# A four-layer graph network on one core: the 128x64 row-end transposes as transpose instructions instead of fp32 products with the identity

## The chip, the cores and the metric

One core of one Trainium2 chip runs the whole program in one launch. The metric is the device time of that launch in microseconds. The engines named below are TensorE (PE; its weight loads are shown apart, as PEld), VectorE (DVE), ScalarE (ACT), GpSimd (POOL) and SyncE (SP), which issues the big transfers.

## The reference

`x` is 8192x64 and `adj` is 8192x8192, both fp32. Every layer adds its output to x and normalises each row (mean 0, variance 1).

```
# layer 0: h = tanh([x, t] @ W1 + b1);  XB = x @ B.T
x = layernorm(x + h @ W2 + b2 + adj @ XB - rowsum(adj) * XB)
# layer 1: Chebyshev, K = 3
T1 = adj @ x;  T2 = 2 adj @ T1 - x;  T3 = 2 adj @ T2 - T1
x = layernorm(x + x @ w[0] + T1 @ w[1] + T2 @ w[2] + T3 @ w[3] + bias)
# layer 2: z = [x, (adj @ x + x) / (rowsum(adj) + 1)] @ W + b;  z = relu(z)
x = layernorm(x + z / norm(z))
# layer 3: support = x @ weight; w = weights 0.5**(rank from the right) of the nonzeros of a row
x = layernorm(x + w @ support + bias)
```

## The kernel before

`adj` doesn't fit on the chip (256 MB), so it is streamed from memory. It is cut into 8x8 blocks of 1024x1024, and each block into four pieces ("pairs") of 1 MB, which land in seven buffers `raw`. SP issues one transfer per pair and waits until the pair seven places back has been used (line 438). The program has five sweeps over pairs, k = 1 to 5, and a last stage, which here is called stage 6.

- Sweep 1 (layer 0) takes all 64 blocks, sweeps 2 to 4 (the three products of layer 1) and sweep 5 (layer 2) each take 36: the work is ordered so that a block's rows and columns are used together. Groups named D and S use a pair with one operand of 64 features (`multiply_one`, line 945: eight fp32 records on PE, the two halves on tiles of 64 columns). Groups named P of sweeps 1 to 4 use it with two operands at once (`multiply_two`): ACT makes a high part `hi` of the pair (line 486), DVE a low part `lo` (line 670), and PE runs twelve products of 128 columns of weights by 512. All products of sweep 5 are `multiply_one`.
- At the end of a row of blocks (1024 rows of x) comes a chain of small steps on PE, ACT and DVE: `comb` (a product that mixes the features), `fin_a` and others (DVE), and so on. These steps stand in each engine's stream at a written place: `due(engine, c, step, k, r)` puts a step behind pair number c of that engine.
- Two of these steps transpose. `tp` turns the row's normalised x (`xr`, 8 tiles of 128 rows by 64 features) into features by rows, in PSUM; ACT copies it to `TT` (line 560), and PE multiplies it with a 64x64 matrix (`w02` after sweep 1, `l3w` after sweep 5, line 1077). `tpx` turns the same tiles of `O` for sweep 5; ACT copies them to `TX` (line 563). `tp` is done 8 times in sweep 1 (line 287), 10 pairs after the row's end, and 8 times in sweep 5 (lines 319 and 340), 14 pairs after it. The last of these (row 7) falls into stage 6 and writes to `PSF`, the others write to `PST`. `tpx` is done 8 times in sweep 5 (lines 304 and 326), two to four pairs ahead of the row's end. So there are 24 transposing steps with 8 tiles each. All go through one helper, `transpose` (lines 989 to 992).
- Stage 6 (layer 3) goes once more through all 64 blocks, as 512 chunks m of 128x1024. DVE counts nonzeros (`M`, line 685), PE turns them into ranks (`rank`, line 1097, four records), ACT turns ranks into weights (`Wf`, line 492), PE multiplies (`weigh`, line 1111, two records).

An fp32 product shows as two weight loads and two matmul records in the trace, an fp32r or bf16 product as one of each.

Of the kernel before, what the change touches and what calls it, by code (L numbers as in the profile page):

```python
# [44 lines left out]
def graph_layers(nc, at, x_cols, t_col, b_t, w1, w1_t, b1_c, w2, bias_rows, l1_w, l2_w, l3_w,  # L45
# [5 lines left out]
    P = 128  # L51
    D = x_cols.shape[0]
# [21 lines left out]
    def place(name, shape, dt, at_byte=None):  # L74
        size = 2 if dt == bf16 else 4
        for n in shape[1:]:
            size *= n
        off = (at_off[0] + 31) // 32 * 32 if at_byte is None else at_byte
        if at_byte is None:
            at_off[0] = off + size  # L80
        return nc.alloc_sbuf_tensor_at(name, shape, dt, offset=off), off
# [27 lines left out]
    eye, _ = place("eye", [P, P], f32)  # L109
# [308 lines left out]
    with nc.Block() as block:  # L418
# [493 lines left out]
        def _(pe):  # L912
            mm = nc.tensor.matmul
# [74 lines left out]

            def transpose(dst, src):
                for q in range(Q):  # L990
                    last = mm(dst[0:D, q * P:(q + 1) * P], src[:, q, :], eye[:], start=True, stop=True)  # L991
                return last

            def pst_free(what, r):
# [8 lines left out]
            def step(what, k, r):  # L1003
# [58 lines left out]
                elif what == "tp":  # L1062
                    pe.wait_ge(x_done, tps["tp", k, r])
                    if k == 1 and r:
                        pe.wait_ge(tt_done, r)
                    if (k, r) == (5, NB - 1):
                        pe.wait_ge(psf_free, psf_put["comb", k, r])
                        transpose(PSF_flat, xr).then_inc(tp_done, 1)
                    else:
                        if k == 5:  # L1070
                            pst_free(what, r)
                        transpose(PST, xr).then_inc(tp_done, 1)
                elif what in ("w02", "l3w"):
                    pe.wait_ge(tt_done, tps["tp", k, r])
                    pe.wait_ge(psf_free, psf_put[what, k, r] - 1)
                    for q in range(Q):
                        last = mm(PSF[:, q, 0:D], TT[:, q * P:(q + 1) * P], (w02 if what == "w02" else l3w_sb)[:],  # L1077
                                  start=True, stop=True)
                    last.then_inc(w_done, 1)
                elif what == "tpx":  # L1080
                    pe.wait_ge(v_done, v_count[4, I])
                    pst_free(what, r)
                    transpose(PST, O[:, gs(I), :]).then_inc(tpx_done, 1)
                elif what == "rows":
                    rows_out(r)
# [117 lines left out]
```

## Time and profile before

| | us |
|---|---|
| median of 3 runs | 2963.42 (2960.09 to 2966.81) |
| profiled execution | 2965.59 |
| its span | 2963.8 |
| DMA queue of the big transfers | 1143.02 MB, 96.6% of 16 engines |
| mean rate of all transfers | 387 GB/s |

The span is what the trace covers, from the first instruction to the last. A busy PE is not PE at its peak: matmuls are pipelined, and the record of one is as long as its latency. The pace of a series is read from its starts.

### The profile page before, as it was taken

To read this page: it belongs to the slowest core of one execution; us is meant where nothing else is said; L and a number is where in the kernel's file an instruction comes from. 1 tells how busy PE (TensorE), PEld (TensorE's weight loads), DVE (VectorE), ACT (ScalarE), POOL (GpSimd) and SP (SyncE) were. 2 spreads that over 40 slices of the span, in tenths; PEclk is the share of its full clock that TensorE was granted. 3 is DMA by queue.
4 is the path that set the end of the run, shared out by engine and by line. 5 is a ranking of instruction groups with operands and counts; after the bars stand their busy time and mean duration, and the time that the engine had idled before them with its cause. 6 is when DMAs were issued, how large, how long until landed. Compare 5 with 4: busy or idle time off the path is not lost.

```text
span 2963.8 us, 34147 instructions
## 1 busy us (share of the span) xinstructions
PE 2864.1 (97%) x13488; PEld 1818.4 (61%) x13488; DVE 1998.9 (67%) x2033; ACT 1622.5 (55%) x1215; POOL 13.2 (0%) x31
## 2 busy tenths in 40 slices
PE   7999999999999999999999999999888999999998
PEld 3356567776578875788846788654334555555554
DVE  2125365765678875788858888532117999999997
ACT  1125355653466653666625666311006888888887
POOL 0000000000000000000000000000000000000000
PEclk9999999999999999999999999999999999999999
DMA  9999999999999999999999999999999999999995
GB/s 350 416 419 394 400 390 393 377 398 384 421 406 365 371 382 422 410 372 371 371 410 400 365 366 365 399 421 422 421 421 402 372 391 387 387 385 381 385 381 222
DMA packets 158925, 1148.10 MB, mean 387 GB/s; under 512 B 18016, under 2 KB 18256, under 8 KB 19504
## 3 DMA queue, kind: packets, MB, share of 16 engines
q1 hardware_dynamic: 157312, 1143.02, 96.6%
q0 software_dynamic: 1088, 2.48, 0.2%
q8 instruction: 109, 1.79, 0.2%
q10 hardware_dynamic: 368, 0.43, 0.0%
q14 instruction: 48, 0.39, 0.0%
HBM read 1143.75 MB, written 2.10 MB: 387 GB/s over the span
## 4 chain that ended last, share of the span: by engine, by line
PE 79%; DMA 14%; DVE 5%; ACT 2%; issue 1%; ACTq 0%; DVEq 0%
PE ACC L968 24%; PE ACC L1097 15%; DMA raw<-in_at 14%; PE ACC L956 13%; PE ACC L975 12%; PE PSF L1111 4%; PE PST L1111 4%; DVE lo L670 3%; ACT hi L486 1%; PE PSF L1077 1%; PE PST L991 1%; PE PSF L1055 1%; PE PSF L1052 1%; PE PSF L1059 1%; PE PSF L1050 0%
## 5 line engine op out<-in xcount | busy, mean ns | idle before, releaser
L670 DVE TENSOR_TENSOR lo<-raw,hi 128x2048 fp32r<-128x2048 f32 x448 | 1022.5, 2291 | 361.1 <-ACT hi L486 359.6
L486 ACT CAST hi<-raw 128x2048 fp32r<-128x2048 f32 x448 | 856.8, 1913 | 554.8 <-PE ACC L968 337.7
L968 PE MATMUL ACC<-hi,T 128*128 128x512 f32 x3584 | 894.7, 392 | 11.9 <-ACT hi L486 11.9
L968 PEld LDWEIGHTS ACC<-hi,T 128*128 128x128 f32 x3584 | 671.2, 188 | 171.4 <-issue 31.5
L956 PE MATMUL ACC<-raw,XF 128*64 128x512 f32 x2816 | 647.9, 599 | 48.1 <-DMA raw<-in_at 46.2
L685 DVE SCALAR_TENSOR_TENSOR M<-raw,M 128x512 bf16<-128x512 f32 x1008 | 637.6, 686 | 42.0 <-PE ACC L1097 24.8
L492 ACT ACTIVATE Wf<-ACC,w_bias 128x1024 fp32r<-128x1024 f32 x512 | 568.9, 1115 | 131.1 <-PE ACC L1097 130.5
L1097 PE MATMUL ACC<-M,rank_b 128*128 128x512 bf16 x2032 | 529.3, 383 | 10.2 <-ACT Wf L492 6.7
L975 PE MATMUL ACC<-lo,T 128*128 128x512 f32 x1792 | 483.8, 392 | 14.7 <-DVE lo L670 14.4
L956 PEld LDWEIGHTS ACC<-raw,XF 128*64 128x64 f32 x2816 | 209.7, 137 | 421.2 <-issue 292.8
L975 PEld LDWEIGHTS ACC<-lo,T 128*128 128x128 f32 x1792 | 335.7, 188 | 94.8 <-DVE lo L670 25.7
L1097 PEld LDWEIGHTS ACC<-M,rank_b 128*128 128x128 bf16 x2032 | 159.0, 98 | 269.8 <-issue 137.5
L1111 PE MATMUL PST<-Wf,S 128*128 128x512 f32 x512 | 209.2, 489 | 0.0
L1111 PE MATMUL PSF<-Wf,S 128*128 128x512 f32 x512 | 208.7, 489 | 0.3 <-ACT Wf L492 0.3
L1111 PEld LDWEIGHTS PSF<-Wf,S 128*128 128x128 f32 x512 | 97.5, 191 | 37.6 <-ACT Wf L492 0.7
L1111 PEld LDWEIGHTS PST<-Wf,S 128*128 128x128 f32 x512 | 97.6, 191 | 37.0 <-issue 0.3
L848 DVE SCALAR_TENSOR_TENSOR S<-PSF,S 128x512 fp32r<-128x512 f32 x8 | 5.5, 691 | 121.5 <-ACT S L566 121.5
L560 ACT COPY TT<-PST 64x1024 f32<-64x1024 f32 x15 | 15.1, 1009 | 112.0 <-PE PST L991 112.0
L514 ACT COPY SV<-ACC 64x1024 f32<-64x1024 f32 (+1 forms) x32 | 32.2, 1006 | 79.4 <-PE ACC L956 79.3
L791 DVE TENSOR_TENSOR SV<-SV,ACC 64x1024 f32<-64x1024 f32 x28 | 34.1, 1218 | 51.6 <-PE ACC L956 51.4
L798 DVE TENSOR_TENSOR SV<-SV,ACC 64x1024 f32<-64x1024 f32 (+1 forms) x28 | 34.1, 1220 | 49.8 <-PE ACC L956 35.2
L956 PE MATMUL ACC<-raw,ST 128*64 128x512 f32 x256 | 58.1, 598 | 2.0 <-DMA raw<-in_at 2.0
(165 smaller groups left out, 1019.5 us busy)
## 6 DMA issues: line engine op xcount, KB each, us to landing
raw<-in_at SPq DMA_DIRECT2D x1088, 1024.0 KB, 7.3
SV<-in_x_cols SPq DMA_DIRECT2D x8, 256.0 KB, 19.3
out<-O POOLq DMA_DIRECT2D x7, 256.0 KB, 6.4
out<-O ACTq DMA_DIRECT2D x1, 256.0 KB, 2.0
w_sb<-in_w POOLq DMA_DIRECT2D x3, 64.0 KB, 9.5
bias<-in_bias_rows ACTq DMA_DIRECT2D x1, 128.0 KB, 9.6
l1w_sb<-in_l_w POOLq DMA_DIRECT2D x2, 64.0 KB, 8.4
rank_f<-in_rank_mats POOLq DMA_DIRECT2D x1, 128.0 KB, 9.9
```

The costliest lines, as they stand in the source:

```text
L486: nc.scalar.copy(hi[:, n % NH], raw[:, c % NR]).then_inc(hi_done, 1)
L492: nc.scalar.activation(Wf[:, m % NW, :], rank_banks[m % 2], ACT.Exp, scale=-LN2, bias=w_bias[:, 0:1]).then_inc(wt_done, 1)
L514: nc.scalar.copy(SV[part, cols(I)], ACC[acc_of[k, "D", r]][part, :]).then_inc(sv_act, 1)
L670: tt(lo[:, c % NR], raw[:, c % NR], hi[:, n % NH].bitcast(f32), ALU.subtract).then_inc(lo_done, 1)
L685: ins = stt(M[:, (m + 1) % Q, part], src, 0.0, M[:, m % Q, part], ALU.not_equal, ALU.add)
L791: tt(SV[u, cols(I)], SV[u, cols(I)], ACC[acc_of[k, "D", r]][u, :], ALU.add).then_inc(sv_dve, 1)
L798: tt(SV[part, cols(I)], SV[part, cols(I)], ACC[acc_of[k, "P", r]][part, :], ALU.add).then_inc(sv_dve, 1)
L956: ins = mm(acc[ph(s), part], w, raw[:, p.c % NR, s, part], start=p.opens, stop=p.closes)
L968: ins = mm(acc[:, part], w, hi[:, n % NH, s, part], start=p.opens and s == 0 and i == 0, stop=False)
L975: ins = mm(acc[:, part], ws[s][0], lo[:, p.c % NR, s, part], start=False, stop=p.closes and s == 1)
L1097: ins = mm(rank_banks[m % 2][:, part], rank_b[:, mat, :], M[:, slot, part], start=i < 2, stop=i >= len(terms) - 2)
L1111: ins = mm(out_acc[I % 2][:, part], S[:, g, :], Wf[:, m % NW, part], start=o == 0, stop=o == G - 1)
```

## The change

Every one of the eight products with the identity in a transposing step becomes a transpose instruction with the same output, the same input tile and the same identity. In both, the input tile of 128 rows by 64 features is what is loaded as weights, and the 128x128 identity `eye` is what is streamed. Nothing is moved, and all waits and signals are the same.

```diff
             def transpose(dst, src):
                 for q in range(Q):
-                    last = mm(dst[0:D, q * P:(q + 1) * P], src[:, q, :], eye[:], start=True, stop=True)
+                    last = nc.tensor.transpose(dst[0:D, q * P:(q + 1) * P], src[:, q, :], eye[:])
                 return last
```

## Rows read from the trace of the kernel before

**Rows 1.** The page's second part: transfer rate in 40 equal slices of 74 us.

```profile
GB/s 350 416 419 394 400 390 393 377 398 384 421 406 365 371 382 422 410 372 371 371 410 400 365 366 365 399 421 422 421 421 402 372 391 387 387 385 381 385 381 222
```

**Rows 2.** Line 991's instructions: durations ns min/median/max, first and last start.

```profile
L991 PE MATMUL PST<-eye,xr x240: 272/273/323, 129.7 to 2200.8; 128*64 128x128 f32 x120
L991 PEld LDWEIGHTS PST<-eye,O x128: 137/137/137, 1900.0 to 2230.5; 128*64 128x64 f32 x128
L991 PE MATMUL PSF<-eye,xr x16: 272/273/472, 2283.9 to 2285.8; 128*64 128x128 f32 x16
```

**Rows 3.** Stretches: us, busy us of PE, PEld, DVE, ACT, POOL, clock, DMA share, GB/s.

```profile
220.00:244.00 24.00, 24.00 (x129) 11.45 (x129) 3.29 (x4) 4.44 (x4) 0.00 (x0) 1.00 1.01 422
302.00:363.00 61.00, 60.21 (x282) 33.23 (x279) 18.85 (x13) 20.65 (x14) 0.00 (x0) 1.00 1.00 399
398.00:492.00 94.00, 94.00 (x455) 64.43 (x454) 53.79 (x37) 49.41 (x33) 0.00 (x0) 1.00 1.00 399
679.00:726.00 47.00, 46.73 (x232) 26.46 (x231) 25.83 (x29) 16.26 (x15) 0.00 (x0) 1.00 0.92 366
726.00:752.00 26.00, 23.42 (x128) 11.65 (x126) 6.78 (x10) 4.54 (x4) 0.00 (x0) 1.00 1.01 420
1900.00:2237.00 337.00, 310.07 (x1654) 150.38 (x1650) 71.31 (x118) 47.49 (x72) 0.00 (x0) 1.00 1.01 421
2286.00:2950.00 664.00, 661.38 (x3008) 347.61 (x3008) 618.32 (x986) 548.01 (x502) 3.84 (x7) 1.00 0.95 372
```

**Rows 4.** The chain that ended last, sweep 1: start us, us, what.

```profile
232.67 12.23 DMA raw<-in_at
302.13 1.63 PE PST L991 x15
351.73 11.45 DMA raw<-in_at
...
581.88 1.89 PE PST L991 x16
...
736.69 13.77 DMA raw<-in_at
```

**Rows 5.** Timeline of PE around one transposing step of sweep 1.

```profile
397.70 1.80 PE L991 MATMUL PST<-eye,xr 128*64 128x128 f32 x15
399.23 0.64 PE L956 MATMUL ACC<-raw,XF 128*64 128x512 f32 x1
399.34 0.27 PE L991 MATMUL PST<-eye,xr 128*64 128x128 f32 x1
399.44 3.00 PE L956 MATMUL ACC<-raw,XF 128*64 128x512 f32 x12
```

**Rows 6.** The chain that ended last: series of other products on PE.

```profile
675.90 1.81 PE ACC L968 x8
732.85 1.93 PE PSF L1077 x16
```

**Rows 7.** The chain that ended last, around the transposing step in stage 6.

```profile
2281.39 1.73 PE ACC L1097 x4
2283.12 0.85 PE PST L1111 x2
2283.98 2.07 PE PSF L991 x16
2286.05 0.97 PE ACC L1097 x4
...
2287.49 0.88 PE ACC L1097 x4
```

**Rows 8.** Two more stretches, columns as in rows 3.

```profile
2120.00:2140.00 20.00, 15.75 (x68) 4.62 (x69) 1.61 (x4) 0.83 (x2) 0.00 (x0) 1.00 1.01 421
2280.00:2300.00 20.00, 20.00 (x98) 11.66 (x96) 14.74 (x24) 13.51 (x15) 0.00 (x0) 0.91 0.88 340
```

## The prediction, made before the result was known

> **What bounds the kernel now.** I read the rates over the span first, then stretches, then the chain of waits around the 24 transposing steps. The rates [rows 1] have two levels: about 421 GB/s, and 365 to 400. Where they are at 421 the transfers themselves are the bound, since nothing in the span is faster for long; where they are lower, SP is held back by a buffer that PE has not yet given free. So PE time is worth something only in the lower slices, or just ahead of them.
>
> Where do the 24 steps stand? Sweep 5 runs from 1900 to 2237 us, and over these 337 us the rate is 421 with a DMA share of 1.01 [rows 3]. All eight `tpx` steps and seven of the eight `tp` steps of sweep 5 lie in it (line 991 has 128 records for `O` from 1900.0 to 2230.5 [rows 2]). These 15 steps are hidden: PE finishes them and then waits for the next pair anyway, as the stretch 2120 to 2140 shows, where PE is busy for 15.75 of 20 us [rows 8].
>
> The eight steps of sweep 1 begin near 130, 212.4, 302.0, 397.7, 492.2, 581.8, 678.6 and 725.8 us. In the chain, long DMA pieces stand at 232.67, 351.73 and 736.69 [rows 4], and none between 363 and 736: there the chain is nearly all PE. The rule I use: a microsecond saved on PE is kept if the DMA queue idles at least so long between the step and the next place where PE starves. From 220 to 244 the rate is 422, so what the step at 212.4 saves is lost before the starving place at 232.67; the same holds for the step at 130. From 302 to 363 the rate is 399, which is 61 x (1 - 399/421) = 3.2 us of idle queue; from 398 to 492 it is 94 x (1 - 399/421) = 4.9 us, and from 679 to 726 it is 47 x (1 - 366/421) = 6.1 us [rows 3]. The steps at 302.0, 397.7, 492.2, 581.8 and 678.6 are therefore worth what they save, if that is 1 to 3 us each. From 726 to 752 the rate is 420 again: the step at 725.8 is lost before the piece at 736.69.
>
> The 24th step (row 7 of sweep 5, to `PSF`) is in stage 6 at 2283.98 us, on the chain [rows 7]. From 2286 to 2950 PE is busy for 661.38 of 664 us and DVE for 618.32 [rows 3]; four records of 1097 and two of 1111 follow each other without a hole on PE every 1.34 us, so this stage is PE's, and a saving there is kept to the end. So 6 of 24 steps count.
>
> **What the change removes and adds.** A step now is 16 matmul records and 16 weight loads (240 + 128 + 16 = 384 records for 24 steps) [rows 2]. A record lasts 273 ns, but they overlap: in the step at 397.70 PE's next work that isn't the step's starts in stride at 399.44, so the step takes 1.74 us, or 0.109 us per record and 0.217 us per tile [rows 5]. Between groups P it takes 1.89 us (581.88 in the chain) [rows 4], and in stage 6 it takes 2.07 [rows 7], where the clock had fallen (below).
>
> After the change I expect one weight load and one matmul record per tile. The trace has no transpose instruction, so its pace is bounded. Lower end: a single-pass product of 512 columns has a pace of 1.81 / 8 = 0.226 us [rows 6], so 128 columns take 0.057 us. Upper end of a pipelined one: line 1077 loads weights and streams 64 columns in a record every 1.93 / 16 = 0.121 us [rows 6]; that pace can't be the streaming's, which is only half that of a record of line 991 at 0.109, so it is that of the load, of 128 columns there. Line 991 loads 64 columns. The nearest row is thus half of 0.121 for the load, 0.060, and 0.057 for the stream; if load and stream don't overlap fully it is up to the sum, 0.117. I take 0.08 us per tile, 0.64 us per step, as a hidden load that now and then shows.
>
> Savings: three steps between products of line 956 (302.0, 397.7, 492.2) save 1.74 - 0.64 = 1.10 each, 3.3 us; two between groups P save 1.89 - 0.64 = 1.25 each, 2.5 us; the one in stage 6 saves 2.07 - 0.64 = 1.4, less if its clock is low again: I take 1.3. Sum 7.1 us. With 0.057 (0.46 per step) it is 3 x 1.28 + 2 x 1.43 + 1.6 = 8.3; with 0.117 (0.94 per step) it is 3 x 0.80 + 2 x 0.95 + 1.1 = 5.4.
>
> The row-end chains get shorter too (ACT's copy to `TT` starts 1.1 us earlier), but `w02` and `l3w` are written into PE's stream three and four pairs later, and nothing of them waits in the chain; worth nothing. That 192 instructions of each kind are gone from PE's stream is worth nothing beside that, as PE doesn't wait for its instructions.
>
> The Trainium skill has rules in both directions. "Perfetto Trace Analysis", section "Transposes", says to use the transpose instruction wherever a product stands for one, since it skips the arithmetic; and "TensorE: Matmul & The Clock Gate" calls the transpose mode four times faster for fp32 in its list of terms (xbus). By that a tile would go from 0.217 to 0.054 us, which would make the sum about 8.4. No row here shows it.
>
> **Rivals.** First, the forecast: 2963.4 - 7.1 = 2956.3 us (the sum is made in the profiled execution, 2965.59 with a span of 2963.8; that is 2.2 above the median, and I apply the difference to the median). Chance 0.62.
>
> A: **a single record that takes as long as two.** If the transposed data are passed at the four-pass pace, 0.213 us per tile, nothing is saved: 2963.4. For it: only the number of records is sure to fall. Against it: fp32r in one pass is at full pace [rows 6]. Chance 0.12.
>
> B: **sweep 1 gives it back.** If the holes in the transfers of sweep 1 come from the hand-over ACT to DVE to PE in groups P rather than from PE's time, only stage 6 keeps its 1.3: 2962.1. For it: two of the five steps lie between such groups. Against it: the chain in the step's neighbourhood is PE alone [rows 4, 6]. Chance 0.12.
>
> C, the slower side: **transposes that don't pipeline.** If each weight load of a transpose waits until the array is empty, and the transpose until its load is done, a tile takes 0.137 + 0.273 = 0.41 us [rows 2], a step 3.28. It is slower from 0.217 us per tile on, that is as soon as less than half of the 0.41 overlaps. Price: 3 x 1.54 + 2 x 1.39 + 1.2 = 8.6 us, 2972.0; the 15 steps under the transfers keep their cover. With the load hidden but each transpose waiting for the last one's end (0.273) it is 2.18 per step, 3 x 0.44 + 2 x 0.29 + 0.1 = 2.0 us, 2965.4. For it: the tiles before and after are of another shape (64-column tiles), so a drain at a change of mode can't be excluded. Against it: every other fp32 series overlaps. Chance 0.09.
>
> D, slower too: **the clock.** PE starved before 2281, and the four records of 1097 then took 1.73 us instead of 0.88, the two of 1111 0.85 instead of 0.47, before it was back [rows 7]; the stretch's mean granted clock is 0.91 [rows 8], that is, part of it at 1.2 GHz. One such fall costs 0.85 + 0.38 + 0.2 = 1.4 us. If every transposing step of the six brought one, the cost is 8.6 against 7.1 saved: 2964.9. Against it: a shorter step in a solidly busy stretch leaves no hole, and 15.75 busy us of 20 kept the clock at 1.00 [rows 8]. Chance 0.05.
>
> The page "TensorE: Matmul & The Clock Gate", section "Part 4: PE-mode transpose", speaks for C and D: it has about 275 ns per 128x128 transpose inside a kernel (bf16), and says that transposes don't count as busy for the clock. With 0.275 per tile the sum is C's 2965.4, if the figure is a pace; the trace has the same 273 ns as the length of a record whose pace is 0.109 [rows 2, 5], so I read it as a length.
>
> **How the numbers follow.** 0.2% of 2963 is 5.9 us, about what can be told from no change. In the forecast's case the saving runs from 5.4 to 8.3, and the medians move by 1 or 2 us by themselves; I put 0.74 of that case above 5.9. Faster: 0.62 x 0.74 = 0.46. Same: 0.62 x 0.26 + A 0.12 + B 0.12, and a little of the 0.273 price, less what noise takes: 0.41. Slower: C and D, 0.13. The range holds the forecast with both its bounds and 2 us of noise below, and A and B with 1 us above: 2952.5 to 2964.5. It leaves out C and D.
>
> **What would show it.** Right: line 991 has 192 records instead of 384; a step in the chain at 581 takes 0.5 to 0.95 us; the rate of sweep 5 stays 421; in sweep 1 the chain's DMA pieces stay where they are and the sweep ends about 5.8 us earlier; stage 6 begins about 5.8 us earlier and is 1.3 shorter. Wrong: steps of 1.7 us or more (A, C); steps that are short while the lower rates of sweep 1 stay as they are and the sweep's end doesn't move (B); a clock under 1.00 in stretches that had 1.00 (D); or a gain above 9 us, which would mean that steps under the transfers weren't hidden.

## The result

| | median us | runs |
|---|---|---|
| before | 2964.27 | 12 |
| changed | 2960.73 | 12 |
| ratio | 0.9985, 95% interval 0.9978 to 0.9992 | |

The changed kernel is 3.5 us or 0.15% faster; the interval reaches from 0.08% to 0.22%. The forecast was 7.1 us faster, so the time is inside the range given, but only half of the gain came. Two more measurements of the same kernel, on other occasions, gave 0.9991 (0.9982 to 0.9999) and 0.9989 (0.9980 to 0.9998); the medians' differences were 3.5, 2.6 and 3.3 us.

The first view of the changed kernel's profile is line 991's instructions, with durations min/median/max.

```profile
L991 PEld LDWEIGHTS PST<-eye,xr x120: 108/111/113, 129.6 to 2194.0; 128*64 128x64 f32 x120
L991 PE MATMUL PST<-eye,xr x120: 272/273/300, 129.6 to 2194.1; 128*64 128x128 f32 x120
L991 PE MATMUL PST<-eye,O x64: 272/273/300, 1896.3 to 2224.1; 128*64 128x128 f32 x64
L991 PE MATMUL PSF<-eye,xr x8: 272/273/273, 2281.7 to 2282.5; 128*64 128x128 f32 x8
```

There are 120 + 64 + 8 = 192 records where there were 384 [rows 2]. The length of one is unchanged at 273 ns; length isn't pace. The pace is read from PE's timeline around the step that stood at 397.70 [rows 5]:

```profile
396.09 1.06 PE L991 MATMUL PST<-eye,xr 128*64 128x128 f32 x8
397.08 3.65 PE L956 MATMUL ACC<-raw,XF 128*64 128x512 f32 x16
```

The eighth record starts (1.06 - 0.273) us after the first, so the pace is 0.787 / 7 = 0.112 us per tile, and the step takes 0.99 us until the next products start. The chain of waits of the changed kernel has the steps of sweep 1 one by one (start us, us, what):

```profile
211.78 0.99 PE PST L991 x8
301.39 0.99 PE PST L991 x8
...
396.15 1.00 PE PST L991 x8
490.07 0.99 PE PST L991 x8
...
578.99 0.87 PE PST L991 x8
...
674.55 0.87 PE PST L991 x8
...
720.69 0.99 PE PST L991 x8
...
731.12 14.06 DMA raw<-in_at
```

In the chain of the kernel before, the same steps stand at 302.13 and 581.88 [rows 4] and here:

```profile
397.87 1.63 PE PST L991 x15
...
492.38 1.63 PE PST L991 x15
...
678.62 1.89 PE PST L991 x16
```

The last one stands at 725.96. Subtract column from column: the changed kernel is ahead by 0.74, 1.72, 2.31, 2.89, 4.07 and 5.27 us. From each step to the next the lead grows by 0.98, 0.59, 0.58, 1.18 and 1.20. The transfer behind which PE starves at the end of the sweep starts at 731.12 instead of 736.69 [rows 4], which is 5.6 us ahead. Of these, 0.74 were there ahead of the first counted step, and 3.55 came over the last four. Whether the 0.98 over the first counted step (the one at 302) is its doing is looked at under "Products twice".

The lead reaches stage 6 whole, and is then partly lost. Line 1097's records show where that stage begins and ends (first and last start), in the kernel before and in the changed one:

```profile
L1097 PE MATMUL ACC<-M,rank_b x2032: 376/379/650, 2235.6 to 2951.9; 128*128 128x512 bf16 x185
```

```profile
L1097 PE MATMUL ACC<-M,rank_b x2032: 376/380/651, 2230.0 to 2948.5; 128*128 128x512 bf16 x185
```

The stage begins 5.6 us earlier and ends 3.4 us earlier: it takes 718.5 us instead of 716.3, although its own transposing step fell from 2.07 to 0.87 us in the chain. The loss lies ahead of that step: from the first record of line 1097 to the step it is 48.3 us before (2235.6 to 2283.9 [rows 2]) and 51.7 in the changed kernel (2230.0 to 2281.7). The granted clock (the column after the engines' busy times) over these first 60 us tells why. First the kernel before, then the changed one:

```profile
2225.00:2240.00 15.00, 11.46 (x59) 5.39 (x58) 5.33 (x9) 4.51 (x4) 0.00 (x0) 1.00 1.01 421
2255.00:2270.00 15.00, 12.57 (x57) 6.34 (x55) 14.83 (x27) 13.64 (x14) 0.00 (x0) 1.00 1.01 422
2270.00:2290.00 20.00, 17.90 (x81) 9.66 (x78) 17.15 (x30) 14.99 (x17) 0.00 (x0) 0.91 0.99 394
```

```profile
2225.00:2240.00 15.00, 11.37 (x43) 4.31 (x39) 10.94 (x19) 7.30 (x7) 0.00 (x0) 0.89 1.01 420
2255.00:2270.00 15.00, 12.91 (x51) 6.18 (x50) 14.24 (x25) 12.38 (x13) 0.00 (x0) 0.89 1.01 420
2270.00:2290.00 20.00, 17.91 (x85) 10.31 (x84) 14.87 (x26) 15.66 (x16) 0.00 (x0) 0.91 0.90 353
```

Before, the clock fell to 1.2 GHz once, in the third stretch. In the changed kernel it fell in each of the three. What comes of that is the second question of the experiments.

### The profile page after: what moved, and what is told of

It is laid out like the page before. It is cut to its first block, busy times and chain, and to the rows that moved or that the text cites. A ratio compares the mean times of both kernels' runs of the same rounds, so it can differ in the third digit from the quotient of the medians.

```text
span 2960.0 us, 33763 instructions
## 1 busy us (share of the span) xinstructions
PE 2852.6 (96%) x13296; PEld 1776.3 (60%) x13296; DVE 1999.4 (68%) x2033; ACT 1621.9 (55%) x1215; POOL 13.2 (0%) x31
## 3 DMA queue, kind: packets, MB, share of 16 engines
q8 instruction: 107, 1.75, 0.2%
## 4 chain that ended last, share of the span: by engine, by line
PE 78%; DMA 14%; DVE 5%; ACT 2%; issue 1%; ACTq 0%; DVEq 0%
PE ACC L968 24%; PE ACC L1097 15%; DMA raw<-in_at 14%; PE ACC L956 12%; PE ACC L975 12%; PE PSF L1111 4%; PE PST L1111 4%; DVE lo L670 3%; ACT hi L486 1%; PE PSF L1077 1%; PE PSF L1055 1%; PE PSF L1052 1%; PE PSF L1059 1%; PE PSF L1050 0%; PE PST L991 0%
## 5 line engine op out<-in xcount | busy, mean ns | idle before, releaser
L956 PEld LDWEIGHTS ACC<-raw,XF 128*64 128x64 f32 x2816 | 187.2, 136 | 452.2 <-issue 334.7
```

Source lines behind the costliest of these rows:

```text
L956: ins = mm(acc[ph(s), part], w, raw[:, p.c % NR, s, part], start=p.opens, stop=p.closes)
```

## The experiments

The theory after the result, to be tested: the places counted in the prediction are right (five steps of sweep 1 and one of stage 6), a step saves 0.6 or 1.2 us instead of 1.1 or 1.25, and the clock at the start of stage 6 takes some of it back. Rivals: the steps of sweep 5 count too; the shorter steps bring the clock down.

**The changed kernel again, and only one sweep changed.** Runs of the kernel unaltered (e1), and with the transpose instruction in one sweep alone:

```diff
-            def transpose(dst, src):
+            def transpose(dst, src, k):
                 for q in range(Q):
-                    last = mm(dst[0:D, q * P:(q + 1) * P], src[:, q, :], eye[:], start=True, stop=True)
+                    if k == 1:        # e2; k == 5 in e3
+                        last = nc.tensor.transpose(dst[0:D, q * P:(q + 1) * P], src[:, q, :], eye[:])
+                    else:
+                        last = mm(dst[0:D, q * P:(q + 1) * P], src[:, q, :], eye[:], start=True, stop=True)
```

> The changed kernel once more, unaltered: a second profile and more times. Theory (the size was off): a step costs 0.99 us instead of 0.64, so the five counted steps of sweep 1 bring 3 x 0.6 + 2 x 1.2 = 4.2 us, and the time is 4 to 5 us under the kernel before (ratio 0.9985); the falls of the clock at the start of stage 6 (three in the first profile after, one in the one before) are chance and come in another number here. Rival (the shorter steps bring the clock down): three falls again at the same places, and stage 6 again gives back about 2.4 us.

> Transpose instructions in the 8 tp steps of sweep 1 only; sweep 5 and stage 6 keep the products. Theory: the five steps of sweep 1 carry the gain: 4.2 us, ratio 0.9986, the sweep ends 4 to 5 us earlier, and the total differs from the full change by less than 1.5 us. Rival (clock): sweep 5's steps are long again, so the clock falls once at the start of stage 6 as in the kernel before, and this version is 1 to 2.5 us faster than the full change (ratio 0.998). Rival (hidden steps count): much less gain than the full change.

> Transpose instructions in sweep 5 and in the step in stage 6 only; sweep 1 keeps the products. Theory: 15 of the 16 steps are under the transfers, the sixteenth brings 0.9 to 1.2 us at most: within 0.1% of the kernel before, sweep 5's stretch from 1900 to 2237 at 421 GB/s. Rival (hidden steps count): 15 x 0.75 = 11 us faster at most. Rival (clock): 1 to 3 us slower than the kernel before.

| | median us (before beside it: 2964.81) | ratio, interval |
|---|---|---|
| e1 all | 2962.18 | 0.9991 (0.9982 to 0.9999) |
| e2 sweep 1 only | 2962.20 | 0.9992 (0.9983 to 1.0000) |
| e3 sweep 5 and stage 6 only | 2966.52 | 1.0005 (0.9996 to 1.0014) |

Sweep 1 alone has the gain. Sweep 5 with stage 6 alone has none: it is 1.7 us slower by the medians, with an interval that holds no change. (The rival of e3's expectation, 1 to 3 us slower by the clock, is thus as near as the theory.) In e3, sweep 5 runs at the same 421 GB/s as before, with PE busy for 304.52 instead of 310.07 us:

```profile
1900.00:2237.00 337.00, 304.52 (x1539) 121.01 (x1536) 70.53 (x117) 46.67 (x71) 0.00 (x0) 1.00 1.01 421
```

The 15 steps under the transfers leave the rate as it was, as forecast.

In e1 the profile's steps stand at 301.32, 396.44, 490.36, 579.27, 674.83 and 720.98 us: leads of 0.81, 1.43, 2.02, 2.61, 3.79 and 4.98. The lead grows by 0.62, 0.59, 0.59, 1.18 and 1.19: 0.6 per step between products of line 956 and 1.2 per step between groups P. Stage 6 of e1, of e2 and of e3, by line 1097 (line 1100 where the edit moved it):

```profile
L1097 PE MATMUL ACC<-M,rank_b x2032: 376/379/650, 2229.9 to 2945.1; 128*128 128x512 bf16 x185
```

```profile
L1100 PE MATMUL ACC<-M,rank_b x2032: 376/379/650, 2230.8 to 2948.6; 128*128 128x512 bf16 x185
```

```profile
L1100 PE MATMUL ACC<-M,rank_b x2032: 376/379/650, 2236.8 to 2955.0; 128*128 128x512 bf16 x185
```

They take 715.2, 717.8 and 718.2 us. In e1 the three stretches from above have a clock of 1.00, 1.00 and 0.91, as before the change, and the stage is 1.1 us shorter than before. Up to its transposing step it takes as long as before (2229.9 to 2278.1, 48.2 us), so the 1.1 us come at the step or behind it: that is what the shorter step is worth there. But the profiled execution was the fastest of e1's eleven (2958.39, with a median of 2962.18), so it isn't a typical one. In e2 they have 0.89, 0.89 and 0.91, with sweep 5 still made of products, and in e3 0.99, 0.90 and 0.91. So the expectation that e2 would have one fall and be the fastest failed, and with it the rival as stated: the falls don't need short steps in sweep 5, and short steps (e1) don't always bring them.

**Products twice.** The same steps priced from the other side, in sweep 1 (e4) and in sweep 5 with stage 6 (e5):

```diff
             def transpose(dst, src, k):
-                for q in range(Q):
-                    last = mm(dst[0:D, q * P:(q + 1) * P], src[:, q, :], eye[:], start=True, stop=True)
+                for again in range(2 if k == 1 else 1):   # e4; k == 5 in e5
+                    for q in range(Q):
+                        last = mm(dst[0:D, q * P:(q + 1) * P], src[:, q, :], eye[:], start=True, stop=True)
```

> Products as before, but in sweep 1 every transposing step does its eight products twice (same result), 16 records more per step. This prices the same five steps from the other side with a larger lever: theory 5 x 1.71 = 8.6 us slower (ratio 1.0029) if steps at 130, 212 and 726 are covered by the transfers, with the same pattern by step as the gain. Rival (all eight count): 13.7 us (1.0046). Rival (the sweep has slack from another engine's hand-over): under 4 us.

> Products as before, but in sweep 5 and in the one step of stage 6 every transposing step does its eight products twice, 16 records more per step. Theory (the 15 steps are under the transfers): only the one in stage 6 costs, 1.7 us, ratio 1.0006; sweep 5 from 1900 to 2237 stays at 421 GB/s. Rival (they aren't hidden, and the change saved time in them): 16 x 1.71 = 27 us slower, ratio 1.009.

e4: 2973.60, ratio 1.0031 (1.0020 to 1.0043). Its stage 6 begins at 2244.2 us against 2235.6, which is 8.6 us, as much as 5 x 1.71.

```profile
L1098 PE MATMUL ACC<-M,rank_b x2032: 376/379/650, 2244.2 to 2960.5; 128*128 128x512 bf16 x185
```

The sum hides a different pattern by step. These are e4's steps in its chain, and then the first ones of e5, whose sweep 1 is that of the kernel before:

```profile
213.31 3.38 PE PST L992 x31
...
304.52 3.38 PE PST L992 x31
...
399.80 3.38 PE PST L992 x31
```

```profile
301.39 1.63 PE PST L992 x15
...
395.92 1.63 PE PST L992 x15
```

The last four counted steps each make the way to the next step longer by 1.74 or 1.75 us (the next ones stand at 496.06, 587.30, 685.79 and 734.88; from 399.80 to 496.06 it is 96.26 us instead of 94.51), and the last four leads of the change (0.6, 0.6, 1.2, 1.2) are theirs. For the first counted step, at 302, there is no such evidence. From it to the next one it is 95.74, 95.21, 94.68 and 94.53 us in the four profiles with the unaltered products in sweep 1 (before, e10, e3, e5), 94.62 to 95.12 in five with transposes (the first profile, e1, e2, e8, e11) and 92.89 in a sixth (e6), and 95.28 in e4 with twice the products. The spread without any change, 1.2 us, is twice the 0.6 that was to be seen, and the 1.71 us of e4 don't show either: 95.28 lies inside it. What does show in e4 is the step at 212, which was to be covered: 91.21 us to the next one instead of 89.60 (212.53 to 302.13 in the chain of the kernel before). So e4 confirms four of the five steps, 7.0 of its 8.6 us, and that the total comes out as 5 x 1.71 is luck.

e5: 2971.34 against 2964.60, ratio 1.0026 (1.0017 to 1.0035), 6.7 us slower where 1.7 were expected and 27 by the rival. Three stretches of sweep 5, in the kernel before and in e5:

```profile
1900.00:1940.00 40.00, 37.28 (x203) 19.07 (x200) 12.84 (x19) 7.86 (x11) 0.00 (x0) 1.00 1.01 422
1940.00:2020.00 80.00, 80.00 (x473) 47.85 (x473) 26.98 (x44) 16.58 (x26) 0.00 (x0) 1.00 1.01 421
2020.00:2237.00 217.00, 192.79 (x984) 83.47 (x980) 31.49 (x56) 23.05 (x35) 0.00 (x0) 1.00 1.01 421
```

```profile
1900.00:1940.00 40.00, 40.00 (x242) 26.09 (x241) 12.84 (x19) 7.86 (x11) 0.00 (x0) 1.00 1.01 422
1940.00:2020.00 80.00, 80.00 (x501) 52.15 (x500) 22.57 (x36) 15.35 (x24) 0.00 (x0) 1.00 0.95 385
2020.00:2237.00 217.00, 204.85 (x1129) 106.65 (x1130) 33.57 (x58) 21.18 (x34) 0.00 (x0) 1.00 1.01 421
```

In the middle stretch, where the row ends lie close together, PE had kept up with the transfers without a reserve; added work holds them back (385 GB/s; 80 x (1 - 385/421) = 6.8 us of queue lost). In the other two it doesn't. The profile agrees: e5 is 1.9 us ahead at the end of sweep 1 and 4.8 us behind at the start of stage 6 (2240.4). A step that gives nothing when it is shortened can cost when it is lengthened. So the prediction's price for rival C (8.6 us, with full cover in sweep 5) was too low; nothing of this touched the forecast itself.

**What sets the pace of a transpose.** Half of the load (e6), then half of the stream (e7):

```diff
-    last = nc.tensor.transpose(dst[0:D, q * P:(q + 1) * P], src[:, q, :], eye[:])
+    last = nc.tensor.transpose(dst[0:D // 2, q * P:(q + 1) * P], src[:, q, 0:D // 2], eye[:])      # e6
+    last = nc.tensor.transpose(dst[0:D, q * P:q * P + D], src[0:D, q, :], eye[0:D, 0:D])           # e7
```

> Transpose instructions on the first 32 of the 64 features alone: half the weight load, the same 128 columns of identity streamed (the other features are left out, so the output isn't the reference's). A tile's pace in the changed kernel is (1.06 - 0.273) / 7 = 0.112 us, twice what one pass of 128 columns should take. Theory L (load and stream follow each other): the load's share halves and the pace falls to about 0.085. Theory S (an fp32 transpose streams at half the pace of a single-pass product): the pace stays at 0.112.

> Transpose instructions on 64 of the 128 rows of each tile: the same 64 columns of weights, but only 64 columns of identity streamed (half of the rows are left out, so the output isn't the reference's). Theory L (load and stream follow each other): about 0.085 us per tile. Theory S (half pace of the stream): 0.056. A third possibility, a fixed cost per instruction: 0.112 as before, in this kernel and in the one with half the load.

A step in each (PE's timeline):

```profile
394.94 1.05 PE L991 MATMUL PST<-eye,xr 128*32 128x128 f32 x8
```

```profile
2280.04 0.63 PE L991 MATMUL PSF<-eye,xr 64*64 64x64 f32 x8
```

Half the load leaves the pace at (1.05 - 0.273) / 7 = 0.111 us; half the stream, with records of 216 ns, gives (0.63 - 0.216) / 7 = 0.059. (Half the stream also means half the rows in the load; the load's record stays at 108 ns, and e6 has shown that a shorter load changes nothing.) The stream alone sets the pace, here with 32 or 64 columns loaded. It is 0.112 us for 128 columns, where a single-pass product has 0.057 [rows 6], and where one of the two records of the fp32 product had 0.109 [rows 5]. The fp32 transpose instruction therefore costs as much as one of the product's two records, and the gain is the other record. Why one column of it takes twice as long as in a single-pass product isn't shown.

**The clock at the start of stage 6.** PE gets a second, useless first rank product in chunks 4 to 27:

```diff
+                if 4 <= m < 28:
+                    mm(rank_banks[m % 2][:, 0:HALF], rank_b[:, 0, :], M[:, (m + 1) % Q, 0:HALF], start=True, stop=True)
                 for i, (mat, slot, h) in enumerate(terms):
```

> The full change, and in chunks 4 to 27 of stage 6 PE does the first rank product twice (512 columns, 0.22 us each, the result is overwritten by the same one), so that PE has less idle time where it starved and the clock fell (2261 and 2278 in the first profile of the changed kernel). Theory (idle time on PE at the start of stage 6 brings the clock down, and a fall costs about 1.4 us): at most one fall of the clock there, and 1 to 2 us faster than the full change alone. Rival (falls come in any case, or the filler takes PE time that counts): no faster, or up to 24 x 0.22 = 5.3 us slower than the full change.

2959.91, ratio 0.9984 (0.9975 to 0.9993). The clock stayed at 1.00 in all three stretches:

```profile
2225.00:2240.00 15.00, 11.52 (x62) 6.16 (x60) 12.25 (x21) 7.26 (x7) 0.00 (x0) 1.00 1.01 421
2255.00:2270.00 15.00, 13.34 (x60) 6.66 (x60) 14.55 (x27) 12.31 (x13) 0.00 (x0) 1.00 1.01 421
2270.00:2290.00 20.00, 18.34 (x94) 10.76 (x93) 14.57 (x24) 15.64 (x16) 0.00 (x0) 1.00 0.92 359
```

Stage 6 takes 715.8 us (2228.7 to 2944.5), 0.6 more than e1 with one fall and 2.0 to 2.7 less than the profiles with three. Up to the transposing step it is 50.7 us (2228.7 to 2279.4), against 48.2 in e1 with one fall and 51.7 in the first profile with three. So the filler eats most of what it keeps of the clock. The larger part of what it has over the first profile comes much later: near 2890 us that one, e1 and the kernel before have another fall (from 2880 to 2900 the clock is 0.91), and e8 has none (1.00). In the times e8 can't be told from the change alone. That it was the filler that kept the clock isn't shown by one profile, and the first of the three stretches lies ahead of it in part.

**The unaltered kernels once more, and a version beyond the change.** e10 is the kernel before, e11 the changed one. e9 turns two tiles at a time in sweep 1, and multiplies with a block-diagonal matrix:

```diff
+    TP, _ = place("TP", [P, BLK // 2], f32, UT_at)
-    w02, _ = place("w02", [D, D], f32)
+    w02, w02_at = place("w02", [P, 2, D], f32)      # w02 in both diagonal blocks, 0 elsewhere
...
+    nc.scalar.copy(TP[:], PST[:, 0:HALF]).then_inc(tt_done, 1)   # k == 1, in place of the copy to TT
...
+    for j in range(Q // 2):
+        last = nc.tensor.transpose(PST[:, j * P:(j + 1) * P],
+                                   xr[:, 2 * j:2 * j + 2, :].rearrange("p q d -> p (q d)"), eye[:])
...
+    for j in range(Q // 2):
+        last = mm(PSF[:, 2 * j:2 * j + 2, 0:D], TP[:, j * P:(j + 1) * P], w02[:], start=True, stop=True)
```

(To make room, `both` lies in w02's second half and is made during sweep 4.)

> A further version: in sweep 1 a transpose instruction takes two neighbouring tiles at once (128 rows by 128 features, output on all 128 partitions), so 4 per step instead of 8, and w02 becomes 4 products with a block-diagonal 128x128 matrix instead of 8 with 64x64. The runs with half the load and half the stream say that the stream sets the pace of a transpose, 0.107 us per 128 columns; so a step is 4 x 0.107 + 0.1 = 0.53 us instead of 0.99, and w02 4 x 0.217 = 0.87 us (plus 0.1) instead of 1.93. Theory: 0.45 + 1.0 us less on PE for each of the five steps of sweep 1 that count, 7 us under the full change, 10 to 12 us under the kernel before (ratio 0.996). Rival (a load of 128 columns isn't hidden and sets the pace, 0.19 us): the transposing step is 0.86 us, 5 us under the full change. Rival (w02 stands where the transfers bind): 2 us under the full change.

> The kernel before, unaltered, for a second profile: how far the times of single steps of the program move by themselves. Theory (falls of the clock at the start of stage 6 come by chance): their number may differ from the one fall of the first profile. In sweep 1 the hand-over of transfers stays within 1 us of the first profile, with no step pattern of 0.6 and 1.2 us.

> The changed kernel a third time, on the chip of the run with pairs of tiles: theory (4.2 us of sweep 1 and 1.1 of stage 6, less what the clock takes) 3 to 5.3 us under the kernel before; rival (only half of sweep 1's gain reaches the end in most executions) 2 to 2.5 us.

e9: 2951.52 against 2964.69, ratio 0.9953 (0.9939 to 0.9966): 13 us faster than before and 10 us faster than the change. The chain of waits around one of its steps, between groups P:

```profile
573.34 0.44 PE PST L1082 x4
573.78 1.85 PE ACC L975 x8
...
581.98 0.89 PE PSF L1091 x8
```

Four transposes take 0.44 us, again 0.11 each with 128 columns of weights instead of 64, which is the stream's pace a third time; the product takes 0.89 us instead of 1.93. That is 1.5 us less than the changed kernel in each of the five steps, 7.4 us. Stage 6 begins at 2222.3 us against 2230.0 in the first profile of the changed kernel, which is 7.7 us, and takes 715.9 instead of 718.5 us, with clocks of 0.93, 0.93 and 0.97 in the three stretches. Together that is the 10 us between the two profiled executions. So about a quarter of them comes from the clock in stage 6 and not from the wider transposes.

e10: one run, 2965.39. The steps stand within 0.4 us of the first profile (302.26, 397.47, 492.00, 581.50, 678.24), with no pattern of 0.6 and 1.2 us, and stage 6 takes 716.0 us with clocks of 1.00, 1.00 and 0.91. e11: 2961.37, ratio 0.9989 (0.9980 to 0.9998). Its steps stand at 301.93, 396.80, 492.19, 581.11 and 676.67, leads of 0.20, 1.07, 0.19, 0.77 and 1.95: it loses 1.5 us between the second and the third, where its chain has a wait for a transfer (at 450.04) that the chains of the first profile and of e1 don't have, and from there on the lead grows by the same 0.6 and 1.2. That wait isn't the change's doing: e3, with the products in sweep 1, has it too (at 451.72). Its stage 6 takes 718.3 us, with clocks of 0.89, 0.89 and 0.91.

## Why the prediction was right, and where its sum was off

- **The time is in the range, in part by luck.** 3.5 us faster lies outside the 5.4 to 8.3 of the forecast's own sum. It is in the range because the range was drawn to hold rivals A and B too. Of the signs named beforehand, stage 6 does begin 5.6 us earlier where 5.8 were said. But it is 2.2 us longer instead of 1.3 shorter, and the clock is under 1.00 in stretches that had 1.00, which was the sign of rival D.
- **Which steps count: right for most, open for one.** Of the forecast's six, four in sweep 1 (at 398, 492, 582 and 679) are shown by the leads and by e4, and the one in stage 6 by the 1.1 us of e1. The 15 in sweep 5 leave the rate as it was (e3), and twice the products at 130 and at 726 cost nothing in e4. The step at 302 was counted for the 3.2 us of idle queue between 302 and 363, but no profile shows its worth, as told above. The step at 212 was said to be covered: shortening it changed nothing (89.61 us to the next one instead of 89.60), but lengthening it cost 1.6. So the rule used, idle time of the transfer queue between the step and the next starving place, was right where PE alone holds the chain, and isn't confirmed where a long transfer comes between two steps.
- **One record per tile: right** (192).
- **The pace after: mis-sized, and the larger error inside the sum.** The forecast had 0.08 us per tile between 0.057 and 0.117, and 0.64 us per step; measured were 0.112 and 0.99 (0.87 between groups P). The reason given for the upper end, a load that shows, was wrong (e6); what stands in its place is a stream that takes as long per column as in one record of the fp32 product. The rule of the Trainium skill that the prediction cited, the transpose mode four times faster for fp32 ("TensorE: Matmul & The Clock Gate", list of terms), doesn't hold in time here: 0.217 us per tile went to 0.112, a factor of 1.9.
- **The step before: mis-sized by 0.1 us.** I took 1.74 us from the timeline's stride. The chain has 1.63, because a product of line 956 on the other 64 columns of the array starts before the last record of the step does [rows 5, the record at 399.23]. So a step between such products saves 1.63 - 0.99 = 0.64, and the leads say 0.6. Forecast for the five: 3 x 1.10 + 2 x 1.25 = 5.8 us. Measured are 2 x 0.6 + 2 x 1.2 = 3.6 for four of them, and 4.2 if the one at 302 is worth its 0.6. The leads at the start of stage 6 are larger all the same (5.6, 5.7, 4.8 and 4.4 us in the first profile, e1, e2 and e11); the rest has no step to go with, and two more kernels with products in sweep 1 stand there 0.0 (e10) and 1.2 us behind (e3). For the one in stage 6: 1.3 forecast, 1.1 measured.
- **With stage 6 that leaves 4.7 to 5.3 us, and 2.6 to 3.5 were measured.** The sum lacks a term here: the forecast has next to nothing for the clock outside rival D. Where it goes shows in the profiles: stage 6 takes 716.3 and 716.0 us in the kernel before, 715.2 in one profile of the changed kernel and 718.5 and 718.3 in the two others, and the long ones are those with two more stretches at a low clock. Up to the stage's transposing step it is 48.1 to 48.3 us in the profiles with one fall there (before, e1, e4, e5, e10) and 51.5 to 51.8 in those with three (the first, e2, e3, e7, e11), so a fall costs about 1.7 us. Rival D had 1.4; two more falls and 1.1 saved make 716.3 - 1.1 + 3.4 = 718.6, against 718.3 and 718.5. D put the falls behind each transposing step, though, and there are none there: it was nearly the right price at another place, the start of stage 6, where PE waits for the other engines.
- **Still open:** by which way the change makes these falls more frequent. Between 2225 and 2300 us the clock falls once in each of the four profiles of kernels with products alone (before, e10, e4, e5). With transposes anywhere it falls once in e1, twice in e6 and e9, and three times in the first profile, e2, e3, e7 and e11 (e8 has the filler and none). Seven of eight against none of four is hard to put down to chance, and the medians point the same way: e3 is 1.7 us slower than before where its step in stage 6 saves 1.1, and e2 is 2.6 us faster with a lead of 4.8. But e2 has its transposes in sweep 1 alone and e3 in sweep 5 alone, e1 is the same kernel as the first, and no run shows how shorter steps would bring a fall. Neither do the profiles say how often an execution that wasn't profiled has them.
- **Rivals A, B and C fell:** the step got shorter (A), sweep 1 kept its gain up to stage 6 (B), and the transposes do pipeline (C).

## What to carry to other kernels

An fp32 transpose instruction halves a product with the identity on PE; it is its stream of identity columns that costs, so feed each one 128 columns of weights, by two 64-wide tiles at once, before counting on the instruction itself. Count only the steps that lie where the transfers are held back by PE, and read a step's length from the chain and not from the stride when its neighbours use half of the array. Compare the starts of single steps over several profiles of the same kernel before putting a lead down to one of them: here a stretch with a long transfer in it varied by 1.2 us by itself, twice what one step was worth. And read the granted clock wherever a gain has to pass a stage that begins with waits: here about 3.4 us went there in five of eight profiles with transposes.

## What the runs showed of the hardware

- The pace of an fp32 transpose is 0.112 us per 128 streamed columns at a granted clock of 1.00, whether 32, 64 or 128 columns of weights are loaded (0.111, 0.112, 0.11), and 0.059 for 64 streamed columns. The length of a record over 128 columns, 273 ns, is the same as that of a product's record and tells nothing of the pace.
- The weight load's record fell from 137 ns [rows 2] to 111 for 64 columns, and it is hidden behind the stream of the transposes: 97 ns for 32 columns (e6) gives the same pace. For the products no run varies the load.
- Eight transposes take 0.99 us in the chain between products on 64-column tiles, and 0.87 us between products on the full array. That the 0.12 us are the change of tile is the likely reading, and no run tests it alone.
- At the start of stage 6 a fall of the granted clock from 2.4 to 1.2 GHz cost about 1.7 us (48.2 us with one fall, 51.5 to 51.8 with three).
